# One layer in Strassen quads: sums begun in PSUM, products reordered, down weights transformed earlier, block transfers

## What was changed

The order of the products in a quad goes from M3, M4, M1, M5, M2, M7, M6 to M3, M4, M5, M1, M2, M7, M6. VectorE writes M3+M4 into the PSUM bank on which M1 and then, after a difference, M7 accumulate; C22 likewise begins in PSUM, on which M6 accumulates. Three sums a quad by VectorE stand where six stood, and two copies by ScalarE where one stood; the epilogues of a quad now all run in the next one. VectorE adds all four down results (GpSimd's two adds are gone).

```diff
-STEPS = [(0, 3, 0, True), (1, 4, 1, True), (2, 2, 2, True), (3, 1, 0, False),
-         (4, 0, 1, False), (5, 6, 2, False), (6, 5, 3, True)]
+M3, M4, M1, M5, M2, M7, M6 = range(7)
+PRODUCT = {M3: (0, 3, 0), M4: (1, 4, 1), M1: (2, 2, 2), M5: (3, 1, 0), M2: (4, 0, 1), M7: (5, 6, 2), M6: (6, 5, 3)}
+ORDER = ((M3, 0), (M4, 0), (M5, 0), (M1, 0), (M2, 0), (M7, 0), (M6, 0))
 def side_plan():
         plan[(4 + i // 2, (1, 4)[i % 2])] = ("z1", i)
-        plan[(13 + i // 2, (2, 5)[i % 2])] = ("z2", i)
+        plan[(14 + i // 2, (3, 6)[i % 2])] = ("z2", i)
 ...
-            for s in (1, 2, 4, 5):
-                plan[(n + 1, s)] = ("h1", h)
+            for m, s in ((n + 1, 4), (n + 1, 5), (n + 2, 0), (n + 2, 1)):
+                plan[(m, s)] = ("h1", h)
 ...
-    for j in range(J_D, NJ):
 ...
+    for i in range(256):
+        plan[(S2_QUAD + i // 2, (2, 6)[i % 2])] = ("s2", i)     # S2_QUAD = 52
 # TensorE, ahead of each product (q is the quad)
+                    if p == M3:
+                        wait_done(e, 11, q - 2)
+                    elif p == M4:
+                        wait_done(e, 22, q - 2)
+                    elif p == M7:
+                        e.wait_ge(s_c11.h, q + 1)
+                    elif p == M6:
+                        e.wait_ge(s_c22.h, q + 1)
+                    elif p == M5:
+                        e.wait_ge(s_m3.h, q + 1)
+                    else:
+                        e.wait_ge(s_w.h, q + 1)
 ...
+                    side(n, [a for a, _b in ORDER].index(p))
 # ScalarE, per quad
+                epilogue(n - 1, 12)
+                if n < NQ:
+                    wait_mm(e, n, M3)
 ...
+                    s_m3.inc(e.copy(mw[n % 2], bank(n, 0)))
                 evacuate(n, 0)
                 evacuate(n, 1)
                 final(n - 1, 0)
+                epilogue(n - 1, 21)
 ...
                 evacuate(n, 2)
+                epilogue(n - 1, 11)
 ...
                 evacuate(n, 3)
+                epilogue(n - 1, 22)
                 evacuate(n, 4)
                 final(n - 1, 3)
+                if n < NQ:
+                    wait_mm(e, n, M1)
 ...
+                    s_vs.inc(e.copy(vs[n % 2], bank(n, 2)))
                 evacuate(n, 5)
 # VectorE, per quad
+                    wait_mm(e, n - 1, M2)
+                    e.wait_ge(s_vs.h, n)
 ...
+                    s_c22.inc(e.tensor_tensor(bank(n - 1, 3), vs[(n - 1) % 2], bank(n - 1, 1), op=ALU.subtract))
 ...
+                    wait_mm(e, n, M4)
 ...
+                    s_w.inc(e.tensor_tensor(bank(n, 2), bank(n, 1), mw[n % 2], op=ALU.add))
 ...
+                    wait_mm(e, n, M5)
+                    e.wait_ge(s_vs.h, n + 1)
+                    s_c11.inc(e.tensor_tensor(bank(n, 2), vs[n % 2], bank(n, 0), op=ALU.subtract))
```

```diff
-                dst = s_d.rearrange("(g e p) t -> g p e t", e=2, p=128)[p][:, :, h * 1024:(h + 1) * 1024]
-                e.dma_start(dst, sst[i % 2][:].rearrange("p (e t) -> p e t", e=2)).then_inc(s_ss[i % 2].h, 16)
+                e.dma_start(s_d[block(n)], sst[i % 2][:]).then_inc(s_ss[i % 2].h, 16)
-                e.dma_start(place(out_d, n, p), prev[n % 2][:, o:o + 512]).then_inc(s_po[n % 2][t].h, 16)
+                e.dma_start(out_d[block(n)], xl[m % 2]).then_inc(s_po[m % 2].h, 16)
-            zin = sbq("zin", [128, 1024], BF16)
+            zin = [sbq(f"zin{i}", [128, 1024], BF16) for i in range(2)]
+            def load_ready(j):
+ ...
+                e.dma_start(raw[i % 2][:].bitcast(BF16), wr_d[i]).then_inc(s_wr[i % 2].h, 16)
```

More of the change, by code:

```diff
@@ L74, in part, with block, room, room_before @@
     return (job(n) - J_D) // 8
+def block(n):
+    first = J_WO if kind(n) == "o" else J_D
+    return 2 * ((job(n) - first) % 8) + half_of(n)
+def room(n):
+    m = n - Q_D
+    return m % 3 if part(n) < 3 else m % 2
+def room_before(n):
+    for a in range(n - 1, Q_D - 1, -1):
+        if room(a) == room(n):
+            return a
+    return None
+def slots(n):
+    return [(p, n) for p, _b in ORDER if n < NQ]
+MM = {}
+for _n in range(NQ + 1):
+    for _p, _q in slots(_n):
+        MM[(_q, _p)] = len(MM) + 1
 def _had(n):
@@ L184, in build_program @@
             yst = [sbu(f"yst{i}", [128, 2048], BF16) for i in range(2)]
+            sbu("gap_u", [128, 512], BF16)
+            s2o = [sbu(f"s2o{i}", [128, 1024], BF16) for i in range(2)]
+            wbf = [sbu(f"wbf{i}", [128, 1024], BF16) for i in range(2)]
+            sst = [sbu("sst0", [128, 2048], BF16)]
         with ExitStack() as o_:
[L186 to L192, removed]
+            sst.append(o_.enter_context(nc.sbuf_tensor("sst1", [128, 2048], BF16)))
+        with ExitStack() as d_:
+            sbd = lambda *a: d_.enter_context(nc.sbuf_tensor(*a))
+            sl = [sbd("sl0", [128, 2048], BF16)]
+            prev2 = sbd("prev2", [128, 2048], F32)
+            xl0 = sbd("xl0", [128, 2048], F32)
+            gb = sbd("gb", [128, 512], BF16)
+            sl.append(sbd("sl1", [128, 2048], BF16))
         xt = [b5d[:, i, 1].rearrange("p k t -> p (k t)").bitcast(F32) for i in range(7)]
         xt += [(f16[:, 0:2048], f16[:, 2048:4096], stg[:, 0:2048])[i % 3] for i in range(9)]
-        prev = [f16[:, i * 2048:(i + 1) * 2048] for i in range(2)]
+        prev = [f16[:, 0:2048], f16[:, 2048:4096], prev2[:]]
+        xl = [xl0[:], prev2[:]]
         ps = [gctx.enter_context(nc.psum_tensor(f"ps{i}", [128, 512], F32)) for i in range(6)]
@@ L224, in build_program @@
[L224 to L229, removed]
@@ L230, in build_program @@
-        PREV_STORES = {n: i // 2 + 1 for i, n in enumerate(m for m in range(2 * J_D, NQ) if part(m) < 3)}
+        s_wb = [sem("wb0"), sem("wb1")]; s_s2m = sem("s2m"); s_s2e = sem("s2e"); s_wrs = [sem("wrs0"), sem("wrs1")]
+        s_pl = [sem(f"pl{i}") for i in range(3)]; s_pst = [sem(f"pst{i}") for i in range(3)]
+        s_po = [sem("po0"), sem("po1")]
+        s_xl = [sem("xl_0"), sem("xl_1")]; s_sl = [sem("sl_0"), sem("sl_1")]
+        s_g = sem("g"); s_gm = sem("gm"); s_fo = sem("fo")
+        DQ = range(Q_D, NQ)
@@ L231, in build_program @@
+        PACC = {n: i for i, n in enumerate(m for m in DQ if part(m) > 0)}
+        LOADS = {n: sum(room(a) == room(n) for a in DQ if part(a) > 0 and a <= n) for n in DQ}
+        STORES = {n: sum(room(a) == room(n) for a in DQ if part(a) < 3 and a <= n) for n in DQ}
         UQ = {n: i for i, n in enumerate(m for m in range(2 * J_UG, 2 * J_WO) if kind(m) == "u")}
@@ L318, in load_raw @@
                 if j >= 1:
-                    wait_sums(e, j - 1, u)
+                    wait_raw_free(e, j - 1, u)
                 e.dma_start(raw[u][:], wj_d[j, u]).then_inc(s_raw[u].h, 16)
+            def load_ready(j):
+                i = j - J_D
+                if i < 2:
+                    wait_raw_free(e, J_D - 1, i)
+                else:
+                    wait_raw_free(e, j - 2, 1)
+                if i == 0:
+                    for k in range(2):
+                        e.wait_ge(s_wrs[k].h, 16 * 64)
+                e.dma_start(raw[i % 2][:].bitcast(BF16), wr_d[i]).then_inc(s_wr[i % 2].h, 16)
             def store_xr(h):
@@ L336, in store_z2, with store_wr, store_side @@
                 e.dma_start(z_d[c // 2, c % 2, s // 8][:, (s % 8) * 512:(s % 8 + 1) * 512], zout[i % 2][:]).then_inc(s_zos[i % 2].h, 16)
[L338 to L342, removed]
+            def store_wr(i):
+                jd, r = divmod(i, 4)
+                e.wait_ge(s_s2e.h, 2 * i + 2)
+                e.dma_start(wr_d[jd][:, r * 1024:(r + 1) * 1024], s2o[i % 2][:]).then_inc(s_wrs[i % 2].h, 16)
+            def store_side(n, s):
+                if (n, s) not in PLAN:
+                    return
+                k, i = PLAN[(n, s)]
+                if k == "z1":
+                    store_z1(i)
+                elif k == "z2":
+                    store_z2(i)
+                elif k == "s2" and i % 2 == 1:
+                    store_wr(i // 2)
             def store_ctx(n, p):
@@ new lines, in load_acc, with load_x_block @@
+            def load_acc(n):
+                wait_room(e, n)
+                e.dma_start(prev[room(n)], acc_d[block(n)]).then_inc(s_pl[room(n)].h, 16)
+            def load_x_block(n):
+                m = fin(n)
+                if m == 1:
+                    e.wait_ge(s_pst[2].h, 16 * STORES[n - 2])
+                if m >= 2:
+                    e.wait_ge(s_po[m % 2].h, 16 * (m // 2))
+                elif m == 0:
+                    for i in range(2):
+                        e.wait_ge(s_wrs[i].h, 16 * 64)
+                e.dma_start(xl[m % 2], xb_d[block(n)]).then_inc(s_xl[m % 2].h, 16)
@@ new lines, in store_out, with load_b @@
+            def store_out(n):
+                m = fin(n)
+                e.wait_ge(s_fo.h, 4 * m + 4)
+                e.dma_start(out_d[block(n)], xl[m % 2]).then_inc(s_po[m % 2].h, 16)
+            def load_b(n, b):
+                for f in range(1, 7):
+                    for h in range(2):
```

(186 more changed lines are left out.)

531 lines of the change are left out of this document (222 added, 309 removed), and 4 rows, old and new, of the table BUILD.

## The program it belongs to

```python
xn = layernorm(x)
phi_q, phi_k = elu(xn @ Wq.T + bq) + 1, elu(xn @ Wk.T + bk) + 1
kv = cumsum(phi_k * (xn @ Wv.T + bv), axis=1)            # over the tokens
s = (phi_q * kv) * SCALE @ Wo.T + bo
z = fwht(xn * SU_ug) / 64                                 # Hadamard, 2048 wide
h = silu(z @ W_gate.T * (Wscale_gate * 64)) * (z @ W_up.T * (Wscale_up * 64))   # 8192 wide
g = silu(fwht(h * SU_dp) / 64 @ W_down.T * (Wscale_dp * 64))
out = x + s * g
```

## Baseline

| | before |
|---|---|
| time, median of 3 | 3680.85 us (3678.64 to 3979.97) |
| profiled execution, span of the slowest core | 3693.7 us (cores 3637.4 to 3693.7) |
| busy: TensorE matmul / VectorE / ScalarE / GpSimd | 91% / 56% / 35% / 52% |
| side matmuls waiting for z rows | 51.9 us |
| matmuls waiting for sums of a new right operand | 36.3 us |
| chain that ended last: TensorE / DMA / VectorE | 70% / 11% / 8% |

### Its profile

One profiled execution on the slowest core, in us unless ns is written; L12 is line 12 of the kernel. 1 busy time (PEld: TensorE's weight loads), 2 busy tenths in 40 slices (PEclk: granted clock), 3 DMA queues, 4 the chain that ended last, 5 costly groups with the idle time before them and its releaser, 6 DMA issues.

```text
span 3693.7 us, 53314 instructions; the slowest of 8 cores (3637.4 to 3693.7 us)
## 1 busy us (share of the span) xinstructions
PE 3364.1 (91%) x15296; PEld 1505.9 (41%) x15296; DVE 2052.7 (56%) x2655; ACT 1278.3 (35%) x2143; POOL 1920.9 (52%) x1465
## 2 busy tenths in 40 slices
PE   2788888898999999999999999999999999897876
PEld 2333333333444444444444444444434344343332
DVE  6777666668444444454454444464353644645866
ACT  5343434333333333333333332333334222232332
POOL 4645353545455554445554445555555475775543
PEclk6899999999999999999999999999999999998988
DMA  6345655444233233233333323354554767768998
GB/s 219 108 139 142 172 160 174 137 147 155 97 115 115 99 113 100 96 109 115 106 106 103 103 98 115 115 175 139 154 149 116 220 196 222 218 197 253 211 220 223
DMA packets 194679, 549.02 MB, mean 149 GB/s; under 512 B 19552, under 2 KB 114016, under 8 KB 150880
## 3 DMA queue, kind: packets, MB, share of 16 engines
q1 hardware_dynamic: 162880, 490.80, 41.0%
q0 software_dynamic: 9216, 33.56, 5.4%
q10 hardware_dynamic: 22304, 21.26, 2.7%
HBM read 432.29 MB, written 146.80 MB: 157 GB/s over the span
## 4 chain that ended last, share of the span: by engine, by line
PE 70%; DMA 11%; DVE 8%; issue 6%; ACT 2%; POOL 2%; SPq 1%; DVEq 0%; ACTq 0%; POOLq 0%
PE ps L642 67%; DMA zin<-z 3%; DMA out<-f 3%; DMA bset<-y 2%; DVE bset L892 2%; PE ps_s L591 1%; DMA f<-acc 1%; PE ps_s L596 1%; POOL wring L499 1%; ACT re L673 1%; DVE stats L992 1%; DVE re L914 1%; DVE f L926 1%; DVE sl L971 1%; DVE stg L1068 1%
## 5 line engine op out<-in xcount | busy, mean ns | idle before, releaser
L642 PE MATMUL ps<-bset,wring 128*128 128x512 bf16 x14336 | 3267.9, 384 | 121.4 <-DVE bset L892 36.3
L499 POOL TENSOR_TENSOR wring<-raw 128x512 bf16<-128x512 f32 x1280 | 1717.1, 1372 | 1321.5 <-PE ps L642 1167.7
L642 PEld LDWEIGHTS ps<-bset,wring 128*128 128x128 bf16 x14336 | 1413.4, 99 | 1875.0 <-issue 245.9
L1044 DVE TENSOR_TENSOR stg<-ps,stg 128x512 f32<-128x512 f32 x256 | 176.7, 690 | 598.7 <-PE ps L642 572.0
L831 ACT COPY stg<-ps 128x512 f32<-128x512 f32 x256 | 149.5, 584 | 941.8 <-PE ps L642 941.8
L786 ACT CAST wring<-raw 128x512 bf16<-128x512 f32 x512 | 289.2, 619 | 202.2 <-DMA raw<-wj 183.3
L1073 DVE TENSOR_TENSOR stg<-stg,ps 128x512 f32<-128x512 f32 x256 | 175.0, 684 | 183.8 <-PE ps L642 183.7
L1057 DVE TENSOR_TENSOR stg<-ps,stg 128x512 f32<-128x512 f32 x256 | 175.9, 687 | 177.5 <-PE ps L642 173.4
L521 POOL TENSOR_TENSOR f<-f,stg 128x512 f32<-128x512 f32 x96 | 128.2, 1345 | 269.4 <-DVE stg L1082 194.0
L1089 DVE TENSOR_TENSOR stg<-ps,stg 128x512 f32<-128x512 f32 x240 | 165.2, 688 | 162.7 <-PE ps L642 162.6
L1068 DVE TENSOR_TENSOR stg<-stg,ps 128x512 f32<-128x512 f32 x256 | 174.6, 682 | 129.5 <-PE ps L642 124.6
(11 more groups left out here) (70 smaller groups left out, 1414.3 us busy)
## 6 DMA issues: line engine op xcount, KB each, us to landing
raw<-wj SPq DMA_DIRECT2D x192, 1024.0 KB, 5.7
acc<-f SPq DMA_DIRECT2D x48, 1024.0 KB, 7.4
y<-yst SPq DMA_DIRECT2D x256, 128.0 KB, 2.2
wbf<-wd POOLq DMA_DIRECT2D x64, 512.0 KB, 9.8
bset<-y SPq DMA_DIRECT2D x32, 1024.0 KB, 13.1
f<-acc SPq DMA_DIRECT2D x32, 1024.0 KB, 6.0
z<-zhl SPq DMA_DIRECT2D x64, 256.0 KB, 4.1
zin<-z ACTq DMA_DIRECT2D x64, 256.0 KB, 4.6
```

The lines of the kernel that those rows point to most:

```text
L499: s_ws.inc(e.tensor_tensor(wring[j % 2][:, w * 1024 + u * 512:w * 1024 + (u + 1) * 512], raw[u][:, a * 512:(a + 1) * 512], raw[u][:, b * 5 ...
L642: ins = e.matmul(bank(n, role)[:], wring[j % 2][:, w * 1024 + k * 128:w * 1024 + (k + 1) * 128], b5d[:, b, h, k, :], start=(first and k == ...
L1044: s_w.inc(e.tensor_tensor(mw[n % 2], bank(n, 1)[:], mw[n % 2], op=ALU.add))
```

## Measured

The edit cost 10.8% of the run time.

The changed kernel is slower: it takes 4089 to 4096 us, 1.1077 times the kernel before (95% interval 1.1018 to 1.1137), where 3800 us was forecast. These are three of its six runs; in the other three the cores of one die ran at a lower granted clock than those of the other, and they took 4283 to 4520 us. The profiled execution spans 4088.2 us, 394.5 us more than the 3693.7 us of before.

A forecast was written before the change was run, and what follows sets the result against it. TensorE, busy throughout the steady stretch, was taken as the bound. 3681 + 154 + 22 (up/gate) + 7 (plain quads) + 0 (projections) - 25 - 40 (down parts) = 3799, so 3800 us, range 3715 to 3880.

The forecast's parts named there:

- M7's pause in the gate quads: Up/gate quads with slot 4 used: M7 waits about 2.4 us behind ScalarE's slot-4 evacuation, 64 times, 154 us added.
- the up quads' small ones: Up quads: two epilogues queue ahead of ScalarE's copy, 0.35 us in each of 64, 22 us added.
- The clock: TensorE: clock 1.00 in the steady stretch before; the sum has no term for a lower clock after pauses.
- The projections: Projection quads: 77 us of z-quad pauses and longer ScalarE queues eat the z gain of up to 60, term 0.
- The down parts: Down parts: idle time saved, 25 us from the middle parts and 40 from the end net of new waits.
- The way to a faster kernel: Slot-4 quads: waits near 1 us if engines pass work on faster, about 3670 us; faster by over 2% had 0.07.
- a share of 7 us: Plain quads: the chain to M7 takes about 1.85 us against 1.73 of M2, 0.1 lost each, 7 us added.

## Looking back

### Why the prediction was right in its direction and wrong in its size

**M7's pause in the gate quads: right.** The forecast said that TensorE would end M2 and its side matmul and then wait about 2.4 us, because ScalarE evacuates that side matmul before it copies the bank for the difference that M7 needs. The trace has pauses of 2.16 and 2.38 us. With the up quads' small ones they were to cost 154 + 22 = 176 us over 64 pairs of quads; measured were 138 to 150 us of idle time, by core, over 60 pairs. Moving the copy alone ahead of that evacuation took the idle time of these quads from 150 to 22 us, their time at 1.2 GHz from 137 to 7 us and the stage from 1775 to 1612 us. This is the main cause of the measured slowdown: a wait for M2 put ahead of work that only needed M1, in a list that an engine works off in order. Over the whole kernel M7's waits took 455.2 us. The Trainium skill, "TensorE: Matmul & The Clock Gate", section "Architectural detail: the array is 16× 32×32, not 1× 128×128", calls the queues of ScalarE and VectorE strict first in, first out; the trace agrees, with ScalarE idle for 2.05 us in front of a copy that could have run.

**The clock: the failed step.** The sum priced each pause by its idle time alone, 119 us more in all, and the lower clock behind it at nothing. In the trace the idle time grew by 238.5 us, and TensorE's busy time by 156.0 us for the same matmuls, two fifths of the 394.5 us. Of the 156, 23 are a stretch at 0.81 of the full clock in quads 48 to 55 that other cores did not have; nearly all the rest is in the gate and up quads (71) and the projections (55). There a pause of 2.38 us was followed by 3.4 us at 1.2 GHz, and such stretches made up 137 us of the gate and up quads 56 to 175 (none before) and 220 us of the projections (62 before). With the copy moved ahead they fell to 7 us in the gate and up quads. In the kernel before, with no other part of the change, sixty pauses of about 1.6 to 1.7 us put into the same quads left 0 to 31 us at 1.2 GHz, and pauses of 2.2 us 38 to 160 us, by core. The trace of the kernel before already showed it: 340 us of the last stages with 67 us of idle time ran at a mean clock of 0.91, and 500 us of gate and up quads without idle time at 1.00. The Trainium skill, "TensorE: Matmul & The Clock Gate", section "A second HAM failure mode: psum-queue depth-cycling", tells of a kernel whose small pauses between groups of matmuls make the clock swing between two levels; this trace agrees, 1.00 falling to 0.51 for 3.4 us.

**The projections: failed too.** The forecast priced the new pauses there at 77 us and let what the z rows' second buffers save cancel them, a term of 0 us. Measured were +130 us, 763 to 893: 75 of idle time and 55 of clock. The saving came (the 51.9 us of waiting for z rows are gone), but M7's waits there took 167.5 us. The evacuation of slot 4 was only part of it: moving copy and difference ahead of slot 4 brought the stage to 860 us, and moving them ahead of the weight casts, slot 3 and the epilogue of C22 as well, to 793. In the lists each epilogue of a k or q quad is two passes of ScalarE and one or two of VectorE behind them; the forecast had named such queues without pricing them. How much each piece ahead of the copy cost stays open.

**The down parts: mis-sized.** Gains of 25 and 40 us were taken, as idle time saved. The first three down parts went from 692 to 642 us and the last from 307 to 296, together 61 less, of which 256 x 0.2157 = 55 us are only the down weights' matmuls carried to earlier quads. The idle time stayed, 49 to 45 us in the first three parts and 81 to 81 in the last. The last part's DMA waits went, but M7 waited 72.3 us there, since the difference stood behind silus and final products; with copy and difference moved ahead of them that part took 271 to 273 us, 48 to 52 of them idle.

**The way to a faster kernel** that the forecast thought strongest, about 3670 us, rested on pauses near 1 us; they were over twice that.

The sum with what was measured, by stage (start, projections, quads 48 to 55, quads 56 to 175, output, first three down parts, last part): 2 + 130 + 35 + 273 + 16 - 50 - 11 = 395 us. For quads 48 to 55 and the output the forecast had nothing but a share of 7 us for all quads without a side matmul in slot 4; 23 of the 35 are the stretch at 0.81.

What the rest of the change is worth stays open: with copy and difference as early in their lists as they can stand, the kernel took 3928 to 3945 us on a chip where the kernel before took 3865 to 3944, about 1.4% more by the medians, with a wait of 96.3 us for the second difference, the one that M6 needs, in the projections. No run had both differences on time.

### What to carry to other kernels

When a result must go through two engines before the next matmul, put its first step in each engine's list ahead of everything that waits for a later matmul: here one copy moved two lines up was worth 163 us in one stage. Price a repeated pause of TensorE by idle time and clock together; look in the trace for the granted clock of stretches with pauses of that length. And work carried from one stage to another is no gain by itself: the down weights' matmuls took 55 us from the down parts, whose idle time stayed, and 52 of them came back in the gate and up quads, where TensorE had no time free.

### What the runs showed of the hardware

Sixty pauses of 1.6 to 1.7 us in some 1700 us left TensorE's clock nearly alone (0 to 31 us at 1.2 GHz by core), while sixty of 2.2 us in the same places brought 38 to 160 us at 1.2 GHz. At the full clock 94 of 301 of the longer pauses were followed by a stretch at 1.2 GHz and 2 of 207 of the shorter; at 0.81 it was 144 of 179 and 16 of 273.

The chip of the experiments granted 0.81 of the full clock for part of every profile, 441 us of the gate and up quads of the kernel with the shorter pause and 1887 us of the changed kernel's in one run with the copy moved, while on the first chip all eight cores ran the kernel before's 1502 us of gate and up quads at 1.00. The first chip had 0.81 elsewhere, and not by whole dies: in the changed kernel's quads 48 to 55 cores 6 and 7 had 123 and 126 us of it and cores 4 and 5, of the same die, none. The Trainium skill, "TensorE: Matmul & The Clock Gate", section "Seeing it yourself", tells of a limiter that takes a die to 13/16 of the clock once three of its cores run dense matmuls and holds it while they do; the 0.81 agrees, but the first chip's 1502 us at 1.00 with eight cores busy and its pairs of cores at 0.81 do not, and there the measurement decides.
